# A vision tower on one core: the routed experts' rows are summed by POOL in place of VectorE

### What is the reference?

```python
h = tokens(x)
h = h + attention0(layernorm(h))
h = h + L0_ffn(layernorm(h))           # shared expert + 2 of 8 routed experts
h = h + attention1(layernorm(h))       # 12 heads, strided causal mask
h = h + L1_ffn(layernorm(h))           # here the nested-width MLP + attention

# L0_ffn, for each token
weights = top-2 scores / their sum
y = expert(flat, w1s, w2s, w3s)        # shared
routed = sum over k of weights[k] * expert_k(flat)
return y + routed
```

### What was edited?

POOL does the additions of a duo as three operations (weights times rows for both tiles and both experts, then two additions), on whole duos. VectorE waits for the semaphore `combined` where it did its four operations. POOL's additions of duo 1 stand behind the gather of duo 2 and ahead of the root of duo 1, which the clearing of `qp` follows.

```diff
+            def add_experts(d, j):
+                pool.wait_ge(gathered[j], 32 * (d - j) + 64)
+                two = slice(2 * d, 2 * d + 2)
+                pool.tensor_tensor(got[:, :, two], got[:, :, two], wk[:, :, two].unsqueeze(3).to_broadcast([P, TOPK, 2, D]), ALU.mult)
+                pool.drain()
+                pool.tensor_tensor(h[:, two], h[:, two], got[:, 0, two], ALU.add)
+                pool.drain()
+                ins = pool.tensor_tensor(h[:, two], h[:, two], got[:, 1, two], ALU.add)
+                ins.then_inc(combined, 1)
+
             gather(0, 0)
             gather(1, 1)
+            pool.wait_ge(weights_set, 1)
+            pool.wait_ge(shared_added, 1)
+            add_experts(0, 0)
             root(A1, 0, 0)
             gather(2, 0)
+            add_experts(1, 1)
             root(A1, 1, 1)
             for j in range(2):
                 ins = pool.memset(qp[j], 0.0)
...
             def attention_step(d, j, more):
                 if more:
+                    add_experts(d + 2, j)
                     root(A1, d + 2, j)
...
-            dve.tensor_tensor(h, h, shared_y, ALU.add)
-            dve.drain()
-
-            def add_experts(d, j):
-
-                dve.wait_ge(gathered[j], 32 * (d - j) + 64)
-                for k in range(TOPK):
-                    for i in range(2):
-                        row = h[:, bass.ds(2 * d + i, 1), :].rearrange("p o d -> p (o d)")
-                        dve.scalar_tensor_tensor(row, got[:, k, bass.ds(2 * d + i, 1), :].rearrange("p o d -> p (o d)"),
-                                                 wk[:, k, bass.ds(2 * d + i, 1)], row, ALU.mult, ALU.add)
-                    dve.drain()
+            dve.tensor_tensor(h, h, shared_y, ALU.add).then_inc(shared_added, 1)
...
             def attention_step(d, j):
                 less_maximum(A1, d, j, True)
-                add_experts(d + 2, j)
+                dve.wait_ge(combined, d + 3)
                 normalised_duo(A1, d + 2, j)
...
-            add_experts(0, 0)
+            dve.wait_ge(combined, 1)
             normalised_duo(A1, 0, 0)
-            add_experts(1, 1)
+            dve.wait_ge(combined, 2)
             normalised_duo(A1, 1, 1)
```

More of the change, by code:

```diff
@@ L239, in vit @@
         gathered = [sem("gathered0"), sem("gathered1")]
+        weights_set = sem("weights_set"); shared_added = sem("shared_added"); combined = sem("combined")
         NAMES = "xr ve rs xn xt_mm xt k_mm q kx v_mm vx s_mm mx sub e pt_mm pt o_mm rden ao at_mm at h".split()
@@ L1321, in _ @@
             dve.drain()
-            dve.tensor_tensor(wk, wk, gsum.unsqueeze(1).to_broadcast([P, TOPK, TILES]), ALU.mult)
+            dve.tensor_tensor(wk, wk, gsum.unsqueeze(1).to_broadcast([P, TOPK, TILES]), ALU.mult).then_inc(weights_set, 1)
             with dve.Fori(2, MTILES // 2) as it:
```

### What does the profiler show before the change?

One profiled execution on the slowest core, in us unless ns is written; L12 is line 12 of the kernel. 1 busy time (PEld: TensorE's weight loads), 2 busy tenths in 40 slices (PEclk: granted clock), 3 DMA queues, 4 the chain that ended last, 5 costly groups with the idle time before them and its releaser, 6 DMA issues.

```text
span 782.2 us, 17772 instructions
## 1 busy us (share of the span) xinstructions
PE 651.9 (83%) x6352; PEld 574.9 (74%) x6353; DVE 444.6 (57%) x1136; ACT 297.1 (38%) x578; POOL 141.9 (18%) x169
## 2 busy tenths in 40 slices
PE   4888888865989699999999539888697999999996
PEld 4887777754888578777878425777586888888885
DVE  1466665555786345444544434576757566667742
ACT  1233332333465234443434213454232355544452
POOL 2022222013077210000000150424400000000000
PEclk9788888875899899999999858999975999999999
DMA  6364646435045141111010340111000000000000
GB/s 231 100 196 141 177 144 180 128 98 172 21 147 159 43 78 30 30 30 30 30 30 26 119 122 1 36 26 32 11 1 1 1 7 7 7 7 7 8 7 7
DMA packets 35331, 51.40 MB, mean 66 GB/s; under 512 B 9128, under 2 KB 25308, under 8 KB 35034
## 3 DMA queue, kind: packets, MB, share of 16 engines
q1 hardware_dynamic: 27002, 36.33, 15.1%
q0 software_dynamic: 8288, 14.48, 7.0%
HBM read 39.39 MB, written 11.33 MB: 65 GB/s over the span
## 4 chain that ended last, share of the span: by engine, by line
PE 52%; DVE 16%; issue 11%; POOL 7%; DMA 6%; ACT 4%; DVEq 4%; SPq 0%; POOLq 0%; ACTq 0%
PE banks L629 15%; PE banks L638 6%; POOL moe_rows_in L428 4%; DMA stage<-moe_dram 4%; PE banks L514 3%; PE banks L507 3%; PE banks L518 2%; PE banks L713 2%; PE banks L714 2%; PE banks L519 2%; PE banks L748 2%; DVE xn L1086 2%; PE banks L816 2%; PE banks L817 2%; PE banks L702 1%
## 5 line engine op out<-in xcount | busy, mean ns | idle before, releaser
L629 PE MATMUL banks<-xt,w 128*128 128x128 f16 x2160 | 153.3, 222 | 0.0
L629 PEld LDWEIGHTS banks<-xt,w 128*128 (+1 forms) x2160 | 135.4, 98 | 13.7 <-issue 0.8
L1249 DVE TENSOR_SCALAR upc<-banks 128x384 f32<-128x384 f32 x72 | 40.1, 556 | 98.6 <-PE banks L629 98.6
L881 ACT COPY xc<-banks 128x512 f32<-128x512 f32 x56 | 32.8, 586 | 139.2 <-PE banks L507 139.1
L451 POOL DMA_INDIRECT got<-moe_rows_out,gather_at x32 | 30.9, 966 | 174.6 <-DMA moe_rows_out<-ysb 165.8
L638 PE MATMUL banks<-w2r,eh 128*128 (+1 forms) x648 | 60.0, 246 | 1.2 <-DVE eh L1255 0.9
L457 POOL TENSOR_TENSOR rs<-ve,neghalf 128x2 f32<-128x2 f32 x24 | 18.7, 777 | 227.2 <-DVE ve L1082 227.2
L939 ACT ACTIVATE sil<-banks 128x384 f32<-128x384 f32 x72 | 34.9, 491 | 64.5 <-PE banks L629 61.0
L942 ACT CAST eh<-h 128x384 f16<-128x384 f32 x72 | 36.6, 508 | 54.3 <-DVE h L1252 54.3
L638 PEld LDWEIGHTS banks<-w2r,eh 128*128 128x128 f16 x648 | 47.8, 97 | 9.4 <-issue 2.3
L507 PE MATMUL banks<-ident,xn 128*128 128x128 f32 x128 | 25.8, 336 | 30.7 <-DVE xn L1086 30.5
(11 more groups left out here) (218 smaller groups left out, 1338.8 us busy)
## 6 DMA issues: line engine op xcount, KB each, us to landing
stage<-moe_dram SPq DMA_DIRECT2D x36, 384.0 KB, 3.4
patches<-x_patches_dram POOLq DMA_DIRECT2D x16, 384.0 KB, 4.6
stage<-moe_dram SPq DMA_DIRECT2D x18, 288.0 KB, 5.5
xg<-moe_rows_in SPq DMA_DIRECT2D x36, 96.0 KB, 1.9
moe_rows_out<-ysb SPq DMA_DIRECT2D x36, 96.0 KB, 1.6
moe_rows_in<-rows SPq DMA_DIRECT2D x4, 672.0 KB, 6.8
w_f<-ffn_w_dram SPq DMA_DIRECT2D x1, 1536.0 KB, 9.7
w_f<-ffn_w_dram SPq DMA_DIRECT2D x1, 1484.0 KB, 6.7
```

What stands on the lines that cost most here:

```text
L629: mm = pe.matmul(o, w, xt16[par][:, x, :], start=(i == 0), stop=(i == 4))
L1249: dve.tensor_scalar(upc[g], banks[:, 3 + g, 0:3 * P], LIMIT * XSCALE * WSCALE, -LIMIT * XSCALE * WSCALE, ALU.min, ALU.max).then_inc(M["cli ...
```

### How fast was the old version?

| what | before |
|---|---|
| three runs, median (lowest to highest) | 787.79 us (782.32 to 793.63) |
| the profiled execution, its own time | 784.07 us |
| its span in the profile | 782.2 us |
| busy PE / VectorE / ScalarE / POOL | 83% / 57% / 38% / 18% |
| share of the chain that ended last: PE, DVE, POOL, DMA | 52%, 16%, 7%, 6% |
| POOL gathers `got` (L451), 32 of them | 30.9 us busy, 966 ns each |
| from issue to landing of such a gather, median (longest) | 2.9 us (8.0 us) |
| VectorE additions `h<-got,wk,h` (L1337), 32 of them | 407 to 420 ns each |
| granted TensorE clock, 440 to 456 / 456 to 470 / 470 to 482 us | 0.63 / 0.50 / 0.80 |
| the same, 482 to 550 us | 1.00 |

### What did the forecast say?

It took VectorE's wait for gathered rows and POOL's fetches and roots, in turn, to bound the kernel's end. From 787.8 us, plus 7.3 at the start, minus 2 in the steps, it forecast 793 us, range 787 to 801.

### Faster or slower?

Change in run time: +1.8%.

The changed kernel took 797.56 us (median of four runs, 793.53 to 800.23). The kernel before, with one more run beside it, took 785.06 us (780.45 to 793.63). The ratio is 1.0175 with a 95% interval of 1.0093 to 1.0256: slower, by 12.5 us of the medians, though the interval leaves open whether by more or less than 2%. One run of all, 803.24 us of the kernel with one early drain, fell in a slower state at a lower granted clock and is left out.

What follows compares the result with a forecast made beforehand.

Steps and rivals of the forecast that it cites:

- Within 2%: Whole kernel: time within 2% of before, chance 0.88; faster by over 2% had 0.02, slower by over 2% 0.10.
- The start: Start of attention: POOL's additions for duos 0 and 1 make the qp memset, and ScalarE waiting for it, 7.3 us later.
- 2.3 + 3.9 + 1.2: Start of attention: 2.3 us more for duo 0, 3.9 for duo 1's additions ahead of the memset, 1.2 for variances.
- the additions of duo 0: Start of attention: POOL's three operations take 3.4 us, 3.9 us with starts and drains, against VectorE's 1.6 us.
- The sum: Start of attention: the terms for the delay up to ScalarE's wait for the qp memset, about 7.3 us.
- The steps: Six attention steps: VectorE loses some 1.7 us of work each, but only 0.3 us a step comes back, 2 us in all.
- The bound: Attention steps: PE's weighted values end at 517.99, the reciprocal began at 518.36, so only 0.3 us a step is gained.
- POOL's own ring: Attention steps: POOL's root, gathers, landing, additions and variances take about 12.9 us of the 13.4 us period, nearly binding.
- The way to clearly slower: Additions take 7.8 us beside busy VectorE: ring 16.8 us, start 15 us later, about 823 us; slower by over 2%: 0.10.

Runs made afterwards that it cites:

- the kernel with one early drain: The changed kernel with one more POOL drain in the expert stage, behind its loads of the shared rows; 792.57 us (median of 7 runs), ratio 1.0095 to the kernel before.

### Why the time lay in the range, and which terms were wrong

**Outcome.** The forecast was 793 us in a range of 787 to 801 us, 5 us slower than before. The time was 797.6 us, 12.5 us slower. The time lay within the range because the range reached 13 us above the 787.8 us that the forecast started from; direction and place of the loss were right, its size was less than half of what was measured. "Within 2%", given a chance of 0.88, is neither shown nor refuted by an interval of 1.0093 to 1.0256. The cause of the measured outcome is the start of attention: with POOL adding only the rows of duos 0 and 1, and VectorE all others as before, the kernel took 796.56 us against 784.16 us, a loss as large as the whole; with POOL adding only duos 2 to 7 it took 788.06 us, a ratio whose interval (0.9992 to 1.0081) holds 1.

**The start, forecast as 7.3 us.** (Its terms, 2.3 + 3.9 + 1.2, add up to 7.4 us, and the last was called 1.3 us a sentence earlier.) The mechanism held: POOL's additions delay the root of duo 0; those of duo 1 stand ahead of the memset of `qp` in POOL's queue, and the variances behind them are no longer hidden. ScalarE's copy of `xr`, which waits for the memset, began 9.6 us later, counted from VectorE's addition of the shared rows (37.3 against 27.7 us). The term that was mis-sized is the additions of duo 0, put at 3.9 us with starts and drains. The operations took 3.45 us, as estimated, but duo 0 took 7.36 us, with 3.77 us of it behind the first drain. With semaphore waits in place of the drains that gap was 0.07 us, `xr` came 4.0 us sooner, and the stretch from the shared addition to duo 0's attention output fell from 66.7 to 62.0 us. Duo 1 took 4.36 us and was close, and the variances behind it 1.30 us. The 9.6 us are then, to rounding, 5.8 us for duo 0 (7.36 against 1.57), 4.4 us for duo 1 and 1.3 us of variances, less 1.8 us that no term had: work on duo 0's gathered rows began 15.5 us behind the shared addition here and 17.3 us behind it before (15.7 to 16.8 us in the other kernels where POOL does it). This hid a part of the mis-sized term; nobody had forecast it.

**What follows `xr`.** The sum ended at ScalarE's copy. The stretch up to duo 0's output grew by 10.9 us, 1.3 us more than the copy's delay. PE's twelve matmuls of `beta` account for that: 6.8 us, begun at a granted clock of 0.50, against 5.5 us. This is no steady price: with POOL adding only duos 0 and 1 these matmuls ran at 1.00, and the stretch behind `xr` took 27.2 us, against 28.1 us before. Clearing `qp` ahead of the additions brought `xr` back to 28.7 us behind the shared addition, and still the stretch took 66.8 us. PE then waited 3.17 us for duo 1's rows; it came to them 4.3 us sooner than in the changed kernel, and lost this again in matmuls at a granted clock of 0.50, which is 1.2 GHz (9.6 us for those of `beta`). So the memset's place in the queue was the wait that ended last in the changed kernel. With it gone, duo 1's late rows are the next wait, and the clock takes what is left; whether the clock fell because of the wait is not shown.

**The steps, forecast as 2 us gained.** The bound was right: a step in which POOL and VectorE do not meet lasted 13.04 us against 13.37 us, the 0.3 us forecast, since PE's weighted values set the reciprocal. Three things were left out. POOL's last addition falls on VectorE's two subtractions in three of the five steps behind the first; the pair then takes up to 1.95 us in place of 1.15 us, and such a step lasts 13.84 us where the clock stays at 1.00. In place of a gain that is a loss of 0.5 us for each such step: with POOL's last addition made to wait for the subtraction, the first addition met it in all of the five steps behind the first, and the steps up to duo 5 took 76.4 us against 74.7 us. Second, the granted clock fell to 0.50 in parts of two steps of the profiled execution, and these lasted 17.8 us, some 4 us more than the 13.84 us. This execution was the slowest of four, at 800.2 us, so its 81.0 us are not the usual price. The other kernels in which POOL adds duos 2 to 7 took 75.3 to 76.7 us there, 0.6 to 2 us more than before. Together with 10.9 us of the start this makes 11.5 to 12.9 us, near the 12.5 us measured. Third, the step that ends with duo 5 gave more than 0.3 us: it lasted 19.3 us against 20.9 us, and 19.9 us in three of the other kernels, although its pair of subtractions was stretched. There VectorE's normalisation, held up for 6.46 us behind POOL, bounds the step, and it began 1.0 us sooner without the additions ahead of it.

The meeting agrees with what the Trainium skill says in "SBUF — State Buffer", section "SBUF: two separate sides": VectorE and GpSimd share a pair of ports under an exclusive lock, which a VectorE operation with two SBUF inputs takes against a GpSimd operation that reads SBUF, and the loser waits for the whole instruction. By that rule it is the subtraction, with both inputs in SBUF, that suffers. The trace agrees: beside POOL's first addition, at 508.51 to 509.50, VectorE's maximum over one SBUF input (from 508.83) took 1.08 us as always.

**POOL's own ring, put at 12.9 of 13.4 us.** The size was right, 13.1 us by the rows (7.7 us from root to product, 4.1 us of additions with drains, 1.3 us of variances), and it never bound. With semaphores for drains or without, VectorE found the rows of duo d + 2 ready when its subtraction ended, or under 0.1 us later; only where POOL's last addition was made to wait for the subtraction did VectorE stand 1.2 us for it, and the step was no longer for that. What the ring set was the phase: POOL's product starts 7.7 us behind its last root (530.06 to 537.79 in the changed kernel), its last addition 10.8 us behind it, at 540.87, and VectorE's next pair of subtractions began at 540.77.

**The way to clearly slower, additions twice as long beside a busy VectorE.** It did not happen: an addition took at most 1.37 us in place of 0.99 us in the changed kernel.

### What carries over to other kernels?

Work that moves to another engine is paid for at that engine's place in the chain of the first items, where nothing hides it, and gained only in the steady state: price the two apart, and look for what stands behind it in the new engine's queue. Here the steady state had 0.3 us a step to give, since PE stood right behind VectorE, while the first two duos cost 10.9 us. Between dependent operations of POOL behind DMAs that it issued itself, use a semaphore wait: drains cost 0.15 to 4.1 us here, the wait 0.07 us. An operation of POOL that reads SBUF should not run while VectorE does its critical operation on two SBUF inputs; the longest that POOL held VectorE up here, 5.7 us at its normalisation of the last duo (with one SBUF tensor as input), stood in the kernel before the change and was not touched by it.

### What did the runs show of the hardware?

- A drain of POOL behind DMAs that POOL issues takes time, even where their data have landed. In the changed kernel no DMA moved between 458.5 and 461.2, and POOL's first addition began at 461.21, 3.77 us behind the end of the product. The gap was 4.10 us where the first drain came behind four more gathers, 1.05 us behind eight gathers with one drain earlier on, 0.48 to 0.88 us behind four, 0.15 us behind none.
- Two large operations of VectorE and POOL block each other by whole instructions: pairs of 1.15 us took 1.95 us, and POOL's 0.99 us took up to 1.37 us.
- The same is seen on VectorE's normalisation of the last duo, with one SBUF tensor as input: it took 6.45 us before and 6.46 us after, from 575.55 to 582.01, and POOL's run of memsets and its 128x1536 addition lasted from 575.48 to 581.89. The pair of operations takes 0.73 us otherwise. The change did not touch it.
- POOL's additions took 0.99 us for 384 and 3.41 us for 1536 elements per partition, 2.1 ns for each further element. The Trainium skill has 2.6 cycles per element for such an addition in "GPSIMD Engine Reference", section "Elementwise — side-by-side cycle accounting"; with the 1.2 GHz that the same section counts with, this is an estimate of 2.2 ns, and the trace agrees. The product with its broadcast weights was faster, 1.47 us for 768 elements, where an addition of that size comes to 1.8 us by the two measured ones (an estimate).
- The granted clock fell in the steps of some executions and not of others, with PE's gaps much the same: 0.50 for about 10 us in two steps of the changed kernel, the first time behind gaps of PE of 0.95 and 1.08 us; 1.00 throughout the first four steps of the kernel in which POOL's last addition waited for the subtraction, behind gaps of 0.94 and 1.35 us. What decides was not found.
